# Causal masking by a VectorE reduction and a GpSimd select in place of two matmuls per score tile

**Profiler page.** How to read it: one execution, slowest core, us unless ns; L and a number is a source line. 1 busy time by engine, 2 the same in 40 slices (tenths; PEclk the granted TensorE clock), 3 DMA queues, 4 the chain that set the end, 5 groups by cost and what they waited for, 6 DMA issues and landing times. The chain is left out here.

```text
span 873.9 us, 15115 instructions
## 1 busy us (share of the span) xinstructions
PE 755.2 (86%) x5208; PEld 483.5 (55%) x5209; DVE 521.8 (60%) x1174; ACT 419.7 (48%) x776; POOL 253.8 (29%) x344
## 2 busy tenths in 40 slices
PE   1487989999999999989999999985269999999993
PEld 0212333434434434655655565554269999999992
DVE  3375787788889788678776776623723333333330
ACT  1214767566656666546555455440044444444430
POOL 3423334102222212213110100201235555555542
PEclk9999999999999999999999999876579999999997
DMA  8897517314612511615645503511013333333331
GB/s 145 266 331 173 184 53 230 110 49 106 180 49 61 146 50 37 170 50 164 187 147 164 167 31 121 170 50 48 1 32 50 49 49 49 49 49 48 45 42 18
DMA packets 48434, 89.98 MB, mean 103 GB/s; under 512 B 9351, under 2 KB 33931, under 8 KB 47215
## 3 DMA queue, kind: packets, MB, share of 16 engines
q1 hardware_dynamic: 34346, 63.66, 25.4%
q0 software_dynamic: 10944, 22.97, 12.3%
q10 hardware_dynamic: 3092, 2.67, 1.1%
HBM read 54.87 MB, written 34.15 MB: 102 GB/s over the span
## 5 line engine op out<-in xcount | busy, mean ns | idle before, releaser
L761 ACT ACTIVATE probs<-score_k 128x512 f32<-128x512 f32 (+3 forms) x512 | 249.1, 515 | 223.3 <-PE score_k L1260 113.2
L1042 DVE TENSOR_REDUCE neg_max<-score_q 128x1 f32<-128x512 f32 (+3 forms) x512 | 284.2, 580 | 106.2 <-PE score_q L1244 61.5
L1256 PE MATMUL score_k<-w 99*128 99x512 bf16 (+3 forms) x384 | 138.5, 361 | 12.8 <-DMA w<-max_rows 7.7
L1240 PE MATMUL score_q<-w 97*128 97x512 bf16 (+3 forms) x384 | 143.3, 375 | 5.5 <-DVE neg_max L1042 5.4
L1487 PE MATMUL up<-h_t,up_weights 128*128 128x128 f32 x1248 | 147.8, 277 | 0.0
L1487 PEld LDWEIGHTS up<-h_t,up_weights 128*128 128x128 f32 x1248 | 144.7, 194 | 0.1
L1240 PEld LDWEIGHTS score_q<-w 97*128 97x128 bf16 x384 | 40.4, 105 | 93.6 <-DVE neg_max L1042 56.9
L1606 DVE TENSOR_TENSOR g_t<-up,silu 128x512 f32<-128x512 f32 x39 | 27.0, 692 | 102.5 <-ACT silu L1524 102.5
L1518 ACT ACTIVATE up_weights<-w 128x2048 f32 x39 | 74.4, 1911 | 14.8 <-issue 10.2
L1431 POOL DMA_INDIRECT out<-y,rows_o x39 | 62.6, 1604 | 50.7 <-DVE y L1612 49.8
L1524 ACT ACTIVATE silu<-up 128x512 f32<-128x512 f32 x39 | 23.3, 597 | 112.2 <-PE up L1487 112.2
(11 more groups left out here) (195 smaller groups left out, 977.0 us busy)
## 6 DMA issues: line engine op xcount, KB each, us to landing
w<-in_w POOLq DMA_DIRECT2D x24, 512.0 KB, 5.6
w<-ka_d SPq DMA_DIRECT2D x3, 1536.0 KB, 11.5
w<-qa_d SPq DMA_DIRECT2D x3, 1536.0 KB, 10.9
x<-in_x SPq DMA_DIRECT2D x8, 512.0 KB, 6.9
ka_d<-w SPq DMA_DIRECT2D x4, 768.0 KB, 4.2
qa_d<-w SPq DMA_DIRECT2D x8, 384.0 KB, 4.5
qb_d<-w SPq DMA_DIRECT2D x8, 384.0 KB, 3.5
w<-qb_d SPq DMA_DIRECT2D x2, 1536.0 KB
```

The costliest lines, as they stand in the source:

```text
L761: nc.scalar.activation(probs[:, e % PT_QUADS, i, q0:S], score_k[n % SK_BUFS][:, q0:S], ACT.Exp, scale=SCALE[is_b(cc)]).then_inc(exp_done, 1)
L1042: nc.vector.tensor_reduce(neg_max[:, g, h * NT + i:h * NT + i + 1], score_q[n % SQ_BUFS][:, 0:width], AX.X, ALU.max, negate=True).then_inc ...
L1240: ins = nc.tensor.matmul(score_q[n % SQ_BUFS][:, 0:width], stacks(c)[0][0:ROWS_MAX, j, i * P:(i + 1) * P], stacks(c)[1][0:ROWS_MAX, kv(c, ...
L1256: ins = nc.tensor.matmul(score_k[n % SK_BUFS][:, q0:S], stacks(cc)[1][0:ROWS_EXP, kv(cc, h), kt * P:(kt + 1) * P], stacks(cc)[0][0:ROWS_EX ...
```

**Old kernel.**

- median of 3 runs: 871.22 us (870.68 to 879.4)
- the profiled execution: 875.66 us, its span 873.9 us
- busy, share of the span: PE / DVE / ACT / POOL: 86% / 60% / 48% / 29%
- granted TensorE clock, mean: 0.953
- mask matmuls on score_q (line 1244): 256, 56.7 us busy, mean 221 ns
- mask matmuls on score_k (line 1260): 256, 57.3 us busy, mean 224 ns
- row maxima, all units (line 1042): 512, 284.2 us busy
- exponentials, all units (line 761): 512, 249.1 us busy
- expert phase, line 1487 matmuls: 1248, 147.8 us busy

**Task.**

```python
# block 1: unmasked here (mask of ones), queries from x, keys and values from the context
x = x + tanh(g_xattn) * attention(context, context, layernorm(x), mask)
# block 2
h = rmsnorm(layernorm(x), ln1_w)
q, k, v = split(h @ wqkv.T); q, k = rope(q), rope(k); k, v = repeat(k, 4), repeat(v, 4)
scores = einsum('bqhd,bkhd->bhqk', q, k) * 0.25
scores = where(tril(ones((S, S))), scores, finfo.min)
attn = einsum('bhqk,bkhd->bqhd', softmax(scores), v)
x = x + tanh(g_ffn) * (residual + attn @ wo.T, then rmsnorm, router, 8 experts)
```

**Modification.** The two mask matmuls of each causal tile go. VectorE's row maximum over a causal tile becomes one instruction that adds a mask held in SBUF (zeros, and the triangle in its last 128 columns), writes the sum back to the PSUM tile and reduces it by maximum. It gives the maximum rather than its negative, so in causal units the two instructions that split the maxima multiply by -1. On the score_k side nothing is masked before the exponential; once the four exponentials of a step are done, GpSimd sets to zero the entries of the four diagonal blocks (128 x 4 x 128) where the key is later than the query, and the product with the values waits for GpSimd. In causal units that product is issued one tile later in the step, and two GpSimd pieces of the block ends move two steps later. Two bf16 constants and their copies go, an f32 mask of 128x512 comes.

```diff
@@ -48,7 +48,8 @@
 MAX_ROWS = (97, 98)
 ROWS_MAX, ROWS_EXP = 97, 99
 LEAD = 6
-PV_AT = 1
+PV_AT = (1, 2)
+LOWEST = -3e38
 SQ_BUFS, SK_BUFS, PT_QUADS, VB_BUFS = 3, 2, 2, 3
 QUADS = NG * NT
 TOKENS = B * S
@@ -117,10 +118,8 @@
         x1_d, z_d = scratch("x1_d", (B, P, NT, D)), scratch("z_d", (B, P, NT, D))
 
 
-        ident_bf = sb("ident_bf", [P, P], BF16)
         pick_sum = sb("pick_sum", [P, 2, GH])
-        mask_qk = sb("mask_qk", [P, P], BF16)
-        mask_kq = sb("mask_kq", [P, P], BF16)
+        mask_q = sb("mask_q", [P, S])
         cos_q = sb("cos_q", [P, S])
         sin_q = sb("sin_q", [P, S])
         cos_k = sb("cos_k", [KVH * HD, S])
@@ -193,7 +192,7 @@
 
         bd_q, bd_k = probs[:, 0, 0, 0:P], probs[:, 0, 0, P:2 * P]
         bd_v = probs[0:GH * HD, 0, 0, 2 * P:4 * P].rearrange("p (i m) -> p i m", i=2)
-        masks = probs[:, 0, 1, 0:2 * P].rearrange("p (i k) -> p i k", i=2)
+        mask_qk = probs[:, 0, 1, 0:P]
         wo_a_raw = probs[0:GH * HD, 1, 0:2, :].rearrange("p a (g n) -> p (a g) n", n=D)
 
 
@@ -257,6 +256,7 @@
         max_t_ps, max_hi_done, max_lo_done = sem("max_t_ps"), sem("max_hi_done"), sem("max_lo_done")
         max_row_in = [sem(f"max_row_in{g}") for g in range(NG)]
         exp_ready, exp_done, pv_quads = sem("exp_ready"), sem("exp_done"), sem("pv_quads")
+        later_zeroed = sem("later_zeroed")
         o_copied, sum_ready, rec_done = sem("o_copied"), sem("sum_ready"), sem("rec_done")
         rec_spread, share_ready, o_done, o_paired = sem("rec_spread"), sem("share_ready"), sem("o_done"), sem("o_paired")
 
@@ -649,16 +649,24 @@
 
             def run(c, beside):
                 for j in steps(c, beside):
+                    if (found := behind(j, LEAD + 1, c)) and is_b(found[0]):
+
+                        cc, e = found
+                        wait(pool, exp_done, cc * TILES + GH * (e + 1))
+                        at = P * (e % NT)
+                        diagonal = probs[:, e % PT_QUADS, :, at:at + P]
+                        nc.gpsimd.affine_select(diagonal, diagonal, [[0, GH], [1, P]], ALU.is_ge, 0.0, base=0,
+                                                channel_multiplier=-1).then_inc(later_zeroed, 1)
                     for f, piece in beside.get(j, ()):
                         f(piece)
 
             schedule(run, {
                 "gates": {0: gates}, "prep_a": {0: prep_a, 7: prep_a_thirds},
                 "spread_va": {0: spread_va(0), 1: spread_va(1), 3: spread_va(2), 7: spread_va(3)},
-                "end_a": {-2: end_a_bias, 0: end_a},
+                "end_a": {-2: end_a_bias, 2: end_a},
                 "prep_b": {1: rope_sum(0), 3: rope_sum(1), 5: b_thirds(0), 6: rope_sum(2), 7: b_thirds(1),
                            9: b_thirds(2)},
-                "end_b": {0: end_b}, "weights": {0: expert_weights}, "weights_2": {0: expert_weights_2}})
+                "end_b": {2: end_b}, "weights": {0: expert_weights}, "weights_2": {0: expert_weights_2}})
 
         @block.scalar
         def _(act):
@@ -775,7 +783,8 @@
 
                         cc, g = found
                         wait(act, max_t_ps, cc * NG + g + 1)
-                        nc.scalar.activation(max_rows[:, g, 0, :], misc[0:GH * NT, 0:P], ACT.Copy).then_inc(max_hi_done, 1)
+                        nc.scalar.activation(max_rows[:, g, 0, :], misc[0:GH * NT, 0:P], ACT.Copy,
+                                             scale=-1.0 if is_b(cc) else 1.0).then_inc(max_hi_done, 1)
                     if found := group_behind(j, LEAD + NT, c):
 
                         cc, g = found
@@ -806,8 +815,8 @@
 
                 dve.wait_ge(first_in, 16 * len(first_consts))
                 dve.wait_ge(fold_in, 16 * len(fold_consts))
-                for dst, src in ((ident_bf[:], ident[:]), (mask_qk[:], masks[:, 0, :]), (mask_kq[:], masks[:, 1, :])):
-                    nc.vector.tensor_copy(dst, src).then_inc(fold_copied, 1)
+                nc.vector.memset(mask_q[:, 0:S - P], 0.0)
+                nc.vector.tensor_copy(mask_q[:, S - P:S], mask_qk).then_inc(fold_copied, 1)
                 dve.wait_ge(folded, 2)
                 nc.vector.tensor_copy(wo_a[:], score_q[0][:].rearrange("p (g n) -> p g n", g=2)).then_inc(fold_copied, 1)
 
@@ -1039,9 +1049,14 @@
                             g, h, n = j // GH, j % GH, j * NT + i
                             width = P * (i + 1) if is_b(c) else S
                             wait(dve, score_ready, c * TILES + n + 1)
-                            nc.vector.tensor_reduce(neg_max[:, g, h * NT + i:h * NT + i + 1],
-                                                    score_q[n % SQ_BUFS][:, 0:width], AX.X, ALU.max,
-                                                    negate=True).then_inc(max_done, 1)
+                            row_max, scores = neg_max[:, g, h * NT + i:h * NT + i + 1], score_q[n % SQ_BUFS][:, 0:width]
+                            if is_b(c):
+
+                                ins = nc.vector.tensor_tensor_reduce(scores, scores, mask_q[:, S - width:S], 1.0,
+                                                                     LOWEST, ALU.add, ALU.max, row_max)
+                            else:
+                                ins = nc.vector.tensor_reduce(row_max, scores, AX.X, ALU.max, negate=True)
+                            ins.then_inc(max_done, 1)
                         found = group_behind(j, LEAD + NT + 2, c)
                         if found and i == 0:
                             cc, g = found
@@ -1068,8 +1083,9 @@
 
                         cc, g = found
                         wait(dve, max_hi_done, cc * NG + g + 1)
-                        nc.vector.tensor_tensor(max_rows[:, g, 1, :], misc[0:GH * NT, 0:P], max_rows[:, g, 0, :],
-                                                ALU.subtract).then_inc(max_lo_done, 1)
+                        nc.vector.scalar_tensor_tensor(max_rows[:, g, 1, :], misc[0:GH * NT, 0:P],
+                                                       -1.0 if is_b(cc) else 1.0, max_rows[:, g, 0, :],
+                                                       ALU.mult, ALU.subtract).then_inc(max_lo_done, 1)
                 for f, piece in left_over(beside, j):
                     f(piece)
 
@@ -1098,7 +1114,7 @@
                     ins = nc.tensor.matmul(score_q[0][:, g // 2 * D:(g // 2 + 1) * D], bd_v[:, g % 2, :], wo_a_raw[:, g, :],
                                            start=g % 2 == 0, stop=g % 2 == 1)
                 ins.then_inc(folded, 1)
-                pe.wait_ge(fold_copied, 5)
+                pe.wait_ge(fold_copied, 3)
 
             reader = [None]
 
@@ -1239,10 +1255,7 @@
                             wait(pe, max_done, c * TILES + bank_read(n, SQ_BUFS))
                             ins = nc.tensor.matmul(score_q[n % SQ_BUFS][:, 0:width],
                                                    stacks(c)[0][0:ROWS_MAX, j, i * P:(i + 1) * P],
-                                                   stacks(c)[1][0:ROWS_MAX, kv(c, j), 0:width], start=True, stop=not is_b(c))
-                            if is_b(c):
-                                ins = nc.tensor.matmul(score_q[n % SQ_BUFS][:, width - P:width], ident_bf[:], mask_qk[:],
-                                                       start=False, stop=True)
+                                                   stacks(c)[1][0:ROWS_MAX, kv(c, j), 0:width], start=True, stop=True)
                             ins.then_inc(score_ready, 1)
                         if found := behind(j, LEAD, c):
 
@@ -1255,12 +1268,9 @@
                             wait(pe, exp_done, cc * TILES + bank_read(n, SK_BUFS))
                             ins = nc.tensor.matmul(score_k[n % SK_BUFS][:, q0:S],
                                                    stacks(cc)[1][0:ROWS_EXP, kv(cc, h), kt * P:(kt + 1) * P],
-                                                   stacks(cc)[0][0:ROWS_EXP, h, q0:S], start=True, stop=not is_b(cc))
-                            if is_b(cc):
-                                ins = nc.tensor.matmul(score_k[n % SK_BUFS][:, q0:q0 + P], ident_bf[:], mask_kq[:],
-                                                       start=False, stop=True)
+                                                   stacks(cc)[0][0:ROWS_EXP, h, q0:S], start=True, stop=True)
                             ins.then_inc(exp_ready, 1)
-                        if i == PV_AT and (found := behind(j, LEAD + 1, c)):
+                        if (found := behind(j, LEAD + 1, c)) and i == PV_AT[is_b(found[0])]:
 
                             cc, f = found
                             g, kt = f // NT, f % NT
@@ -1271,7 +1281,10 @@
                                 else:
                                     wait(pe, va_done, cc * NG + g + 1)
                                 wait(pe, o_copied, cc * NG + g)
-                            wait(pe, exp_done, cc * TILES + GH * (f + 1))
+                            if is_b(cc):
```

(8 more changed lines are left out.)

**After the run.** Slower: a run takes 6.7% more time than it did.

The changed kernel takes 933.92 us (median of 4 runs, 931.95 to 935.21) against 875.31 us for the kernel before, run beside it; the ratio is 1.067, 95% interval 1.059 to 1.075. It is slower by some 58 us, outside the predicted range of 842 to 886 us. The medians here take in every execution of a kernel, while the ratios and their intervals leave out the slow and the disturbed ones. In the profiled executions the planning of the expert phase starts at 680.4 us instead of 624.2, and the expert phase itself is as long as before: the 56 us were all lost ahead of it.

What follows compares the result with a forecast made beforehand. TensorE, fullest and paced together with VectorE, was taken as the bound: 31 us removed, 18 to 23 returning as waits, 8 to 13 staying; 871 less 8 gives 863 us, range 842 to 886.

Steps and rivals of the forecast that it cites:

- the fullest engine: Causal units, 390 to 480 us: TensorE's matmuls busy 86.55 of 90 us, VectorE 68.27; the two pace each other.
- Its 10.5 us of waits for row maxima: TensorE's weight loads for score_q: idle 19.5 us, 10.5 of them until a row maximum had freed a bank.
- What the removal saves: TensorE, causal units: 512 mask matmuls at about 0.06 us each are 31 us of stream; 8 to 13 stay.
- The fused row maximum: VectorE, causal tiles: 50 to 150 ns more for each of 256, 13 to 38 us, mostly filling idle time.
- The prediction's strongest way to a slower kernel: Fused maximum costs 250 ns more, VectorE gains 64 us and paces all four causal units; kernel ends near 885 us.
- The step that failed: GpSimd: 64 selects at 1.15 us, 74 us on a mostly idle engine; one tile more, about 0.9 us, covers each.
- The prediction's sum: Of the 31 us removed, 18 to 23 turn into waits for row maxima and the select; 8 to 13 stay.

**Why the prediction was wrong.**

The cause of the measured outcome is the select half of the change: the product with the values waits, in TensorE's in-order stream, for a chain over three engines (TensorE's scores, ScalarE's exponentials, GpSimd's select). The changed kernel without select and later slot took 878.5 us. With the select put in and the product in its old slot it took 936.9 us, 58 us more (the block-end pieces on GpSimd moved two steps too), and the change as made took 933.9. The select half put alone into the kernel before took 918.4 us, 1.049 of before. Part of that is plain waiting (42.1 us of TensorE on GpSimd with the old slot, 22.1 with the later one), part goes with a lower granted clock.

- **What bounds the causal stretch.** The prediction called TensorE the fullest engine, paced together with VectorE. That held: with the 512 mask matmuls simply left out the kernel took 873.7 us, 0.998 of before, and the waits of TensorE's weight loads for row maxima and exponentials rose from 28.1 to 49.7 us. Its 10.5 us of waits for row maxima were those of one of two groups of weight loads; both together waited 21.2 us, so VectorE paced TensorE more than it took it to.
- **What the removal saves.** It estimated 31 us of stream, of which 8 to 13 would stay. Mis-sized: the ratio of 0.998 (0.993 to 1.003) allows 6 us at most.
- **The fused row maximum.** It was estimated at 50 to 150 ns more per tile. It added 42 ns to VectorE's busy time, and the kernel with it and the score_k matmul kept took 869.1 us, 0.996 of before. The Trainium skill, "VectorE: DVE Perf Modes", section "Two Vector instructions with no wait between them", says that an op which also writes out its accumulator is two instructions; the trace agrees, with a read of 139 ns behind each. The prediction's strongest way to a slower kernel, a fused maximum 250 ns dearer, is not what happened.
- **The step that failed: the select is covered by one more tile, about 0.9 us, on an engine that is mostly idle.** The prediction's sum gave the waits for row maxima and for the select together 18 to 23 us, all out of what the removal saved; the select half cost 46 us alone and 55 us on top of the fused maximum. The select itself was cheaper than estimated, 0.67 us against 1.15. But an idle engine is not a ready one. In the changed kernel 22 of the 64 selects stood behind other GpSimd work, and the weight loads of the product waited 25.8 of 30.0 us for these. Shortening the select to 0.23 us gave 20 us back (914.0 us), which shows that it lies on the path.
- **The later slot was taken as free cover.** It is not: moved alone in the kernel before, the product cost 1.7% (889.4 us). It then ran right against the f32 row sums and spreading, with no score tile between, and TensorE's waits for exponentials rose from 6.9 to 20.1 us. With sums and spreading put in another slot the changed kernel took 918.8 us, 15 us less, though the select was better covered there too. The later slot saved about as much waiting as it cost, since with the old slot the time was 936.9.
- **The clock was left out.** Every estimate was made at full clock. Over the causal stretch the granted clock was 0.99 before, 0.92 without the select and 0.86 in the changed kernel; between the last two, TensorE's busy time grew by 28 us for nearly the same matmuls, up to 21 of them by estimate from the clock, and its idle time by 19. After one gap of 5 us a 512-column score matmul took 0.63 us instead of 0.39. The Trainium skill, "TensorE: Matmul & The Clock Gate", section "What's actually happening", says that a gate halves the clock from 2.4 to 1.2 GHz by how busy the array has lately been; the trace agrees as to the two levels, with 0.50 granted from 384.7 to 391.3 us, behind that gap, and 1.00 from 477 to 487 us.
- **The start was left out too.** The first matmul of the changed kernel waited for a constant until 22.96 us, against 19.38 before, and the first score tile started 4.6 us later. These few us have nothing to do with the select: with the select half alone the first score tile started at 49.0 us, against 48.8 before.

What stays open is how the loss in the causal units divides. Pacing the weight DMAs earlier and moving the small chains off GpSimd cut TensorE's waits for the select from 22.1 to 4.7 us, and yet the kernel took 929.1 us, with the clock of the stretch at 0.84. So the waits booked on the select aren't the price of the link by themselves, unless those chains cost VectorE what they saved. In that run most of the block-end pieces were off GpSimd, so their move by two steps is unlikely to be the cause, but it was never undone alone. That the half clock keeps the loss alive is argued from the windows and was not tried apart from the waits. Against it stands that the longest stretch at half clock in the changed kernel, 17 us from 487 us on, came after 10 us in which TensorE was idle for 1.5 us only, and that the fastest execution without mask matmuls (862.4 us) had a mean clock of 0.921, against 0.953 in the profiled execution before.

**What to carry to other kernels.**

When an elementwise step moves to an idle engine, price the link and not the instruction: an in-order engine that must wait for it stops with everything behind it, and in this kernel a stop of 5 us was followed by 7 us at half clock. Look at what stands in front of the step in the idle engine's own queue, and at what stands next to the consumer in its new slot. Taking work off an engine that others pace gives little: leaving out 512 matmuls saved nothing that could be measured here.

**What the runs showed of the hardware that was not expected.**

- The weight load right behind the 128x32 product sat idle for 0.84 us, in the kernel before (a bf16 load) as in the changed one (a 128x128 f32 load), while the matmul part was busy with the product. Idle time of the weight-load part alone isn't time lost.
- The accumulator read of 139 ns mostly overlaps the next instruction: VectorE's busy time rose by 42 ns per tile, for the main instruction and the read together.
- GpSimd's select took 0.67 us on 128x512 f32 elements and 0.23 us on 128x8, where a two-operand GpSimd instruction of 128x512 takes 1.15 us.
- With one constant less to load from HBM, a later constant landed at 22.6 to 23.0 us instead of 18.8 to 20.8, in every trace.
